# Loading cond and norm once, behind x, and spreading cond over the upper partitions with a product

## The chip, the cores and the metric

The kernel runs on all eight cores of one Trainium2 chip. Each core computes 8 of the 64 batch rows and reads its own copy of all the weights; no core talks to another. The metric is the device time in microseconds of the slowest core.

## The reference

x is (64, 64, 256), cond is (64, 64). Two layers follow each other, and both take their conditioning from cond:

```
scale = cond @ norm_w.T + 1                         # one vector of 256 per batch row
h = x * scale[:, None, :] * rsqrt(mean(x*x) + eps)
val, gate = split(h @ up_w.T)                       # 2 x 1024
h = val * gelu(gate)
x1 = act_quant(h) @ weight_quant(down_w).T + x      # rounded to 8 bits, to three levels
dWd = 0.1 * (cond @ Wdd.T + bdd)                    # 128 x 256 for each batch row
dWu = 0.1 * (cond @ Wdu.T + bdu)                    # 256 x 128 for each batch row
out = x1 + relu(x1 @ (Wd + dWd).T + bd) @ (Wu + dWu).T + bu
```

So cond enters twice: through norm_w into the scale, and through the two large generator matrices Wdd and Wdu, which are most of the bytes.

## The kernel before

A core's 512 tokens are four tiles of 128 rows. The instructions of each engine stand in one fixed, hand-written order, and semaphores tie the engines together.

**Loads.** SyncE (SP) issues all loads from one queue, in the order of lines 210 to 221: cond and norm (`cond_norm_sb`), the first of four pieces of up_w (`load_up(0)`), x, the bias row, the other three pieces of up_w, generator chunks 0 and 1, the shared rows, down_w, then chunks 2 to 15. The generators are 16 chunks of 1 MB in 7 slots; from chunk 7 on an issue waits until TensorE has finished the portion that used its slot (line 202). The last chunk comes in three pieces (lines 206 to 208).

**cond and norm.** The host stacks two equal copies of [cond.T, norm_w.T] (64 rows of 8 + 256 numbers each) into 128 rows. The upper copy of norm is not used; that of cond is, since `cond_blocks` (128 x 32) must hold cond in rows 0 to 63 of columns 0 to 7 and again in rows 64 to 127 of columns 8 to 15, times 0.1, with zeros elsewhere. With this block matrix one product makes the generated weights of two column halves at once (`make_portion`, line 600).

**The order at the start.** TensorE (PE) runs 16 warm-up products on a tile of ones, waits for cond and norm, makes the two scale products into `bank_y` (lines 671 to 674), runs 44 more warm-up products, waits for x, turns its four tiles (`turn_x`, line 567), spreads the bias row (line 682) and begins the up products (`up_product`, line 549). VectorE (DVE) clears cond_blocks and places cond (`place_cond`, line 371), adds 1 to the scale (`make_scale`, line 387), makes the low part of the first block of up_w (`low_up_block`, line 169), then multiplies the turned x tiles by the scale (`scale_x`, line 393) and splits off their low parts (`low_h`, line 400). ScalarE (ACT) splits the up weights (`high_up`, line 279), takes mean squares of x (line 284) and rounds h (`high_h`, line 309); its `high_up(1)` stands behind `high_h(1)`, and that waits for scale_x. Each up product is three passes, low times high, high times low, high times high (lines 562 to 564). GpSimd (POOL) makes the ones, the identity `ident` and its bf16 copy `ident_b` (lines 230 to 239), then one low block.

**Later.** PE alternates up products, portions of generated weights (`make_portion`, line 612 in the profile) and the down projection; VectorE turns the portions, POOL and VectorE add the shared weights. The adapter's two products end the kernel: the last output columns need the last chunk, so behind its landing come its portions, their turning, the last up products, an addition and a store.

Of the kernel before, what the change touches and what calls it, by code (L numbers as in the profile page):

```python
# [13 lines left out]
P = 128  # L14
BATCH, SEQ, D, C = 64, 64, 256, 64
# [5 lines left out]
K = D // P  # L21
# [17 lines left out]
DELTA = 0.1  # L39
EPS = 1e-6  # L40
TINY = 1e-5
WARM = (16, 44)
KEEP_WARM = (2, 3)

LAST_PIECES = ((0, 8), (8, 4), (12, 4))
# [13 lines left out]
def build(nc, x_rows, cond_norm, up_w, down_w, gen_w, shared_rows, up_bias, out):  # L59
    with ExitStack() as ctx:  # L60
        def sb(name, shape, dt=F32):
            return ctx.enter_context(nc.sbuf_tensor(name, shape, dt))

        def sem(name):
            return ctx.enter_context(nc.semaphore(name))


        x_in = sb("x_in", [P, TILES, D])
        cond_norm_sb = sb("cond_norm_sb", [P, LOCAL + D])
        cond, norm = cond_norm_sb[:, 0:LOCAL], cond_norm_sb[0:C, LOCAL:LOCAL + D]  # L70
        cond_blocks = sb("cond_blocks", [P, TILE])
        scale_t = sb("scale_t", [P, K, LOCAL])
        up_hi = sb("up_hi", [P, PIECES, K, HALF], F32R)
# [14 lines left out]
        weight_sum = sb("weight_sum", [P, 3])  # L88
        ident = sb("ident", [P, P])
        ident_b = sb("ident_b", [P, P], BF16)  # L90
        ones = sb("ones", [P, P])
        dense = sb("dense", [P, HALF], BF16)
        x1 = sb("x1", [P, TILES, D])
# [13 lines left out]
        with ExitStack() as start:  # L107
# [31 lines left out]
            sem(n) for n in ("cleared", "cond_cleared", "identf_made", "identity_made", "ones_made",  # L139
                             "numbers_made", "table_loaded"))  # L140
        cond_placed, scale_ready, scale_made = sem("cond_placed"), sem("scale_ready"), sem("scale_made")
        up_hi_made, up_lo_gpsimd, up_lo_vector = sem("up_hi_made"), sem("up_lo_gpsimd"), sem("up_lo_vector")
        weights_summed, weights_total, weight_steps, down_q_made = (
            sem(n) for n in ("weights_summed", "weights_total", "weight_steps", "down_q_made"))
# [49 lines left out]
        @block.sync  # L194
        def _(sp):
            def load_up(n):
                sp.dma_start(up_raw[:, n], up_w[n]).then_inc(up_in[n], 16)  # L197

            def load_chunk(c):
                slot = c % SLOTS  # L200
                if c >= SLOTS:
                    sp.wait_ge(portion_made, c - SLOTS + 1)
                if c < CHUNKS - 1:
                    sp.dma_start(chunk[:, slot], gen_w[c]).then_inc(chunk_here[slot], 16)  # L204
                    return
                for (first, steps), here in zip(LAST_PIECES, last_here):
                    piece = slice(first, first + steps)
                    sp.dma_start(chunk[:, slot, piece, :], gen_w[c][:, piece, :]).then_inc(here, 16)

            sp.dma_start(cond_norm_sb[:], cond_norm).then_inc(cond_norm_in, 16)  # L210
            load_up(0)
            sp.dma_start(x_in[:], x_rows).then_inc(x_here, 16)
            sp.dma_start(up_bias_row[:], up_bias).then_inc(up_bias_in, 16)
            for n in range(1, PIECES):
                load_up(n)
            load_chunk(0)
            load_chunk(1)
            sp.dma_start(shared_sb[:], shared_rows).then_inc(shared_in, 16)  # L218
            sp.dma_start(down_raw[:], down_w).then_inc(down_in, 16)
            for c in range(2, CHUNKS):  # L220
                load_chunk(c)
            for g in range(len(GROUPS)):
                sp.wait_ge(out_made, g + 1)
                sp.dma_start(out[:, out_cols(g)], out_sb[:, out_cols(g)]).then_inc(out_stored[g], 16)
            for stored in out_stored:
                sp.wait_ge(stored, 16)

        @block.gpsimd
        def _(pool):
            pool.memset(ones[:], 1.0).then_inc(ones_made, 1)  # L230
            minus_half, eps, one_half, magic = (numbers[:, n:n + 1] for n in range(4))
            for place, value in ((minus_half, -0.5), (eps, EPS), (one_half, 1.5), (magic, ROUND)):
                pool.memset(place, value).then_inc(numbers_made, 1)
            pool.memset(ident[:], 0.0).then_inc(cleared, 1)
            pool.wait_ge(cleared, 1)
            pool.affine_select(out=ident[:], in_=ident[:], compare_op=ALU.not_equal, fill=1.0, base=0,
                               pattern=[[-1, P]], channel_multiplier=1).then_inc(identf_made, 1)
            pool.wait_ge(identf_made, 1)
            pool.tensor_copy(ident_b[:], ident[:]).then_inc(identity_made, 1)

            def inverse_rms(pair):
                tiles = slice(pair * PAIRS, (pair + 1) * PAIRS)
                v, guess, sq, fix, r = (rms[:, n, tiles] for n in range(5))
                of_tiles = lambda number: number.to_broadcast([P, PAIRS])
                pool.wait_ge(squared, (pair + 1) * PAIRS)
                for n, (result, one, other, op) in enumerate((
                        (v, meansq[:, tiles], of_tiles(eps), ALU.add), (guess, v, of_tiles(minus_half), ALU.pow),
                        (sq, guess, guess, ALU.mult), (sq, sq, v, ALU.mult), (fix, sq, of_tiles(minus_half), ALU.mult),
                        (fix, fix, of_tiles(one_half), ALU.add), (r, guess, fix, ALU.mult))):
                    if n:  # L250
                        pool.wait_ge(rms_steps, pair * RMS_STEPS + n)
                    pool.tensor_tensor(result, one, other, op).then_inc(rms_steps, 1)  # L252

            for n, k in LOW_ON_GPSIMD:
                low_up_block(pool, n, k, up_lo_gpsimd)


            pool.wait_ge(numbers_made, 3)
            inverse_rms(0)
            inverse_rms(1)  # L260

            for q in range(DOWN_CHUNKS):
                place_portion(pool, q, placed_gpsimd)


            pool.wait_ge(up_bias_made, 1)
            for t in range(TILES):
                pool.wait_ge(x1_made, t + 1)
                for k in range(K):
                    cols = slice(k * P, (k + 1) * P)  # L270
                    pool.tensor_tensor(x1_biased[:, t, cols], x1[:, t, cols], up_bias_sb[:, cols], ALU.add  # L271
                                       ).then_inc(x1_biased_made, 1)
            for q in range(DOWN_CHUNKS, len(PORTIONS)):
                if q not in PLACED_ON_VECTOR:
                    place_portion(pool, q, placed_gpsimd)
# [93 lines left out]
        @block.vector  # L369
        def _(dve):  # L370
            def place_cond():
                dve.memset(cond_blocks[:], 0.0).then_inc(cond_cleared, 1)
                dve.wait_ge(cond_norm_in, 16)
                dve.wait_ge(cond_cleared, 1)
                for k in range(K):
                    rows = slice(k * C, (k + 1) * C)
                    dve.tensor_scalar(cond_blocks[rows, k * LOCAL:(k + 1) * LOCAL], cond[rows, :], DELTA, None,
                                      ALU.mult).then_inc(cond_placed, 1)

            def make_base():  # L380
# [6 lines left out]
            def make_scale():  # L387
                dve.wait_ge(scale_ready, 1)
                dve.tensor_scalar(scale_t[:].rearrange("p k b -> p (k b)"), bank_y[:, 0:K * LOCAL], 1.0, None,
                                  ALU.add).then_inc(scale_made, 1)  # L390
                dve.wait_ge(scale_made, 1)
# [89 lines left out]
                                  ALU.add).then_inc(out_made, 1)  # L481

            dve.memset(dense[:], 1.0).then_inc(dense_made, 1)  # L483
            place_cond()
            make_scale()
            low_up_block(dve, *LOW_ON_VECTOR[0], up_lo_vector)
            scale_x(0)
            scale_x(1)
            low_h(0)
# [58 lines left out]
        def _(pe):  # L548
# [114 lines left out]
            def warm(products):  # L663
                for _ in range(products):
                    pe.matmul(banks[0][:, 0:P], dense[:, 0:P], dense[:, 0:P], start=True, stop=True)  # L665

            pe.wait_ge(dense_made, 1)
            warm(WARM[0])
            pe.wait_ge(ones_made, 1)
            pe.wait_ge(cond_norm_in, 16)  # L670
            for k in range(K):
                last = pe.matmul(bank_y[:, k * LOCAL:(k + 1) * LOCAL], norm[:, k * P:(k + 1) * P], cond[0:C, :],
                                 start=True, stop=True)
            last.then_inc(scale_ready, 1)
            warm(WARM[1])
            pe.wait_ge(identf_made, 1)
            pe.wait_ge(x_here, 16)
            for t in range(TILES):
                turn_x(t)
            pe.wait_ge(up_bias_in, 16)  # L680
            pe.wait_ge(scale_made, 1)
            pe.matmul(up_bias_ps, ones[0:1, :], up_bias_row[:], start=True, stop=True).then_inc(up_bias_spread, 1)
            up_product(0, 0)
            pe.wait_ge(h_scaled, TILES)
            up_product(0, 1)
            pe.wait_ge(cond_placed, K)
            make_portion(0)
            up_product(1, 0)
            pe.wait_ge(identity_made, 1)
# [108 lines left out]
```

## Time and profile before

| | us |
|---|---|
| median of 3 runs | 75.2 (74.94 to 75.67) |
| the profiled execution | 75.13 |
| its span on the slowest core (core 0) | 73.4 |
| spans of the other cores | 72.0 to 73.0 |
| PE busy / DVE / ACT / POOL on core 0 | 64.8 / 44.7 / 30.0 / 22.8 |

The time is that of the whole execution, the span runs from the first to the last instruction of a core. Times in the rows are microseconds from the start of the span. In a row of the timeline the first number is the start, the second the length from the first to the end of the last of the merged instructions (x4 means four of them), and the bracket names the idle time before it and what ended it. PEld is TensorE's loading of weights, SPq SyncE's queue. In rows of windows each engine has its busy time and its count of instructions. A matmul in plain f32 shows as two passes.

### The profile page before, as it was taken

The numbers are of one execution on the slowest core, as the hardware profiler recorded it, in microseconds if no ns is written. First come the engines' busy times: TensorE is split into PE (matmuls) and PEld (weight loads), VectorE is DVE, ScalarE is ACT, GpSimd is POOL, SyncE is SP. The second block draws the span as 40 slices with busy tenths as digits, with TensorE's granted clock in tenths as the row PEclk, the third lists the DMA queues.
The fourth block names the chain that finished last, engine by engine and source line by source line (L and its number), as shares of the span: only waits on it lengthen the run. The fifth ranks groups of instructions, "written<-read, shape, count | busy, mean of one in ns | idle before, by whom it ended". The sixth has DMA issues, their size and how long they took to land.

```text
span 73.4 us, 1365 instructions; the slowest of 8 cores (72.0 to 73.4 us)
## 1 busy us (share of the span) xinstructions
PE 64.8 (88%) x496; PEld 41.9 (57%) x497; DVE 44.7 (61%) x88; ACT 30.0 (41%) x52; POOL 22.8 (31%) x48
## 2 busy tenths in 40 slices
PE   2899999997999998999999999899999919958940
PEld 2799966672688384574837464644957105613530
DVE  2010379899949694377899695975824553075940
ACT  5204399893085169958770348542222000000000
POOL 5100748971003304012080400266970120400060
PEclk9999999999999999999999999999999999999999
DMA  0989989999899999999999999999999999987331
GB/s 5 141 223 293 284 266 366 351 250 346 302 340 326 353 375 335 340 326 344 326 339 366 353 335 348 339 326 348 344 375 331 304 331 375 322 262 294 118 107 36
DMA packets 4329, 21.72 MB, mean 296 GB/s; under 512 B 481, under 2 KB 994, under 8 KB 2274
## 3 DMA queue, kind: packets, MB, share of 16 engines
q1 hardware_dynamic: 4322, 21.63, 90.0%
q8 instruction: 4, 0.07, 0.4%
q14 instruction: 3, 0.02, 0.1%
HBM read 21.11 MB, written 0.52 MB: 295 GB/s over the span
## 4 chain that ended last, share of the span: by engine, by line
DMA 53%; PE 21%; DVE 9%; SPq 8%; issue 3%; ACT 2%; DVEq 0%
DMA chunk<-in_gen_w 53%; PE bank_g L612 7%; PE bank L562 4%; PE bank L564 3%; PE bank L563 3%; SPq L197 3%; DVE columns L472 2%; DVE quant L431 2%; ACT hid L316 2%; DVE peak L417 2%; PE bank_t L578 2%; SPq L204 2%; PE bank L589 1%; DVE last_columns L468 1%; SPq L218 1%
## 5 line engine op out<-in xcount | busy, mean ns | idle before, releaser
L191 POOL TENSOR_TENSOR w<-columns,base 128x256 f32<-128x256 f32 (+2 forms) x13 | 11.0, 852 | 39.6 <-DVE columns L472 26.7
L612 PE MATMUL bank_g<-chunk,cond_blocks 128*32 128x512 f32 (+1 forms) x128 | 16.2, 583 | 3.4 <-DMA chunk<-in_gen_w 3.4
L472 DVE STREAM_TRANSPOSE columns<-bank_g 128x512 f32<-128x512 f32 x15 | 10.7, 712 | 9.2 <-PE bank_g L612 9.0
L562 PE MATMUL bank<-up_hi,h_lo 128*128 128x512 f32 x32 | 13.3, 415 | 0.2
L564 PE MATMUL bank<-up_hi,h_hi 128*128 128x512 f32 x32 | 12.5, 392 | 0.0
L563 PE MATMUL bank<-up_lo,h_hi 128*128 128x512 f32 x32 | 12.5, 391 | 0.0
L296 ACT ACTIVATE gelu<-bank,rms 128x512 f32<-128x512 f32 x8 | 5.5, 688 | 7.9 <-PE bank L564 7.9
L562 PEld LDWEIGHTS bank<-up_hi,h_lo 128*128 128x128 f32 x32 | 6.0, 188 | 4.2 <-issue 2.5
L409 DVE TENSOR_TENSOR hid<-gelu,bank 128x512 f32<-128x512 f32 x8 | 5.5, 684 | 4.5 <-ACT gelu L296 2.6
L665 PE MATMUL bank<-dense 128*128 128x128 bf16 x60 | 6.7, 311 | 1.5 <-DVE dense L483 1.5
L612 PEld LDWEIGHTS bank_g<-chunk,cond_blocks 128*32 128x32 f32 x128 | 2.7, 108 | 8.1 <-DMA chunk<-in_gen_w 4.7
L665 PEld LDWEIGHTS bank<-dense 128*128 128x128 bf16 x60 | 6.2, 149 | 1.5 <-DVE dense L483 1.5
L564 PEld LDWEIGHTS bank<-up_hi,h_hi 128*128 128x128 f32 x32 | 6.0, 188 | 1.4
L563 PEld LDWEIGHTS bank<-up_lo,h_hi 128*128 128x128 f32 x32 | 6.0, 188 | 1.0
L282 ACT CAST up_hi<-up_raw 128x512 fp32r<-128x512 f32 x8 | 4.6, 617 | 4.5 <-DMA up_raw<-in_up_w 4.5
L171 DVE TENSOR_TENSOR up_lo<-up_raw,up_hi 128x512 fp32r<-128x512 f32 x7 | 4.6, 687 | 2.9 <-ACT up_hi L282 2.8
L303 ACT COPY quant_t<-bank_t 128x512 bf16<-128x512 bf16 x8 | 4.3, 588 | 4.9 <-PE bank_t L578 4.9
L316 ACT ACTIVATE hid<-hid,numbers,peak 128x1024 f32<-128x1024 f32 x4 | 4.9, 1234 | 0.2 <-DVE peak L424 0.2
L417 DVE TENSOR_REDUCE peak<-hid 128x1 f32<-128x1024 f32 x4 | 4.9, 1220 | 0.1
L252 POOL TENSOR_TENSOR rms<-rms,numbers 128x2 f32<-128x2 f32 x6 | 3.6, 594 | 0.5
L271 POOL TENSOR_TENSOR x_biased<-x,up_bias_sb 128x128 f32<-128x128 f32 x8 | 3.6, 482 | 0.0
L578 PEld LDWEIGHTS bank_t<-ident_b,quant 128*128 128x128 bf16 x32 | 1.8, 98 | 3.0 <-issue 2.5
(82 smaller groups left out, 74.8 us busy)
## 6 DMA issues: line engine op xcount, KB each, us to landing
chunk<-in_gen_w SPq DMA_DIRECT2D x15, 1024.0 KB, 20.9
up_raw<-in_up_w SPq DMA_DIRECT2D x4, 512.0 KB, 8.7
down_raw<-in_down_w SPq DMA_DIRECT2D x1, 1024.0 KB, 19.8
shared_sb<-in_shared_rows SPq DMA_DIRECT2D x1, 512.5 KB, 16.7
x_in<-in_x_rows SPq DMA_DIRECT2D x1, 512.0 KB, 7.2
chunk<-in_gen_w SPq DMA_DIRECT2D x1, 512.0 KB, 16.1
chunk<-in_gen_w SPq DMA_DIRECT2D x2, 256.0 KB, 16.3
out<-out_sb SPq DMA_DIRECT2D x1, 256.0 KB, 2.9
```

The source lines that it names most:

```text
L171: engine.tensor_tensor(up_lo[:, n, k, :], up_raw[:, n, k, :], up_hi[:, n, k, :].bitcast(F32), ALU.subtract).then_inc(made, 1)
L191: engine.tensor_tensor(w1[:, matrix, :, :, cols], made.rearrange("p n (k b) -> p b k n", k=K), shared, ALU.add).then_inc(placed, 1)
L296: act.activation(gelu[:, half, :], gate_ps[half][:], ACT.Gelu, scale=rms[:, 4, t:t + 1]).then_inc(gelu_done, 1)
L316: act.activation(values, values, ACT.Identity, scale=peak[:, t, 3:4], bias=magic).then_inc(hid_rounded, 1)
L409: dve.tensor_tensor(hid[:, t % 2, half * HALF:(half + 1) * HALF], gelu[:, half, :], val_ps[half][:], ALU.mult).then_inc(hid_made, 1)
L417: dve.tensor_reduce(top, values, AX.X, ALU.max, apply_absolute_value=True).then_inc(peak_steps, 1)
L472: dve.transpose(columns[:, q % COPIES, cols], portion_ps[q][:, cols]).then_inc(portion_turned, 1)
L562: pe.matmul(bank[:], lo, up_hi[:, piece, k, :], start=(k == 0), stop=False)
L563: pe.matmul(bank[:], hi, up_lo[:, piece, k, :], start=False, stop=False)
L564: last = pe.matmul(bank[:], hi, up_hi[:, piece, k, :], start=False, stop=(k == K - 1))
L612: last = pe.matmul(portion_ps[q][own, 0:steps * TILE], cond_blocks[:], chunk[:, slot, first:first + steps, own], start=True, stop=True, ti ...
L665: pe.matmul(banks[0][:, 0:P], dense[:, 0:P], dense[:, 0:P], start=True, stop=True)
```

## The change

The host's layout stays, with both copies, but only the first 64 rows are loaded, into a tile of 64 partitions, and the load is issued third, behind the first piece of up_w and x. POOL makes `twice`, two 64 x 64 identities side by side. PE runs its 60 warm-up products in one piece, turns x, and only then makes the two scale products; a third product, `twice` against cond, gives cond in rows 0 to 63 and again in rows 64 to 127 of 8 more columns of `bank_y`. VectorE clears cond_blocks at once, makes the first low block, waits for the scale, and places cond from bank_y instead of from the loaded tile. PE's waits for the ones, and for cond_placed, now stand ahead of the bias product.

```diff
-WARM = (16, 44)
+WARM = 60
...
-        cond_norm_sb = sb("cond_norm_sb", [P, LOCAL + D])
-        cond, norm = cond_norm_sb[:, 0:LOCAL], cond_norm_sb[0:C, LOCAL:LOCAL + D]
+        cond_norm_sb = sb("cond_norm_sb", [C, LOCAL + D])
+        cond, norm = cond_norm_sb[:, 0:LOCAL], cond_norm_sb[:, LOCAL:LOCAL + D]
...
+        twice = sb("twice", [C, K, C])
...
-            sp.dma_start(cond_norm_sb[:], cond_norm).then_inc(cond_norm_in, 16)
             load_up(0)
             sp.dma_start(x_in[:], x_rows).then_inc(x_here, 16)
+            sp.dma_start(cond_norm_sb[:], cond_norm[0:C]).then_inc(cond_norm_in, 16)
             sp.dma_start(up_bias_row[:], up_bias).then_inc(up_bias_in, 16)
...
             pool.wait_ge(identf_made, 1)
+            for k in range(K):
+                pool.tensor_copy(twice[:, k, :], ident[0:C, 0:C]).then_inc(twice_made, 1)
             pool.tensor_copy(ident_b[:], ident[:]).then_inc(identity_made, 1)
...
             def place_cond():
-                dve.memset(cond_blocks[:], 0.0).then_inc(cond_cleared, 1)
-                dve.wait_ge(cond_norm_in, 16)
                 dve.wait_ge(cond_cleared, 1)
                 for k in range(K):
                     rows = slice(k * C, (k + 1) * C)
-                    dve.tensor_scalar(cond_blocks[rows, k * LOCAL:(k + 1) * LOCAL], cond[rows, :], DELTA, None,
+                    dve.tensor_scalar(cond_blocks[rows, k * LOCAL:(k + 1) * LOCAL],
+                                      bank_y[rows, K * LOCAL:(K + 1) * LOCAL], DELTA, None,
                                       ALU.mult).then_inc(cond_placed, 1)
...
             dve.memset(dense[:], 1.0).then_inc(dense_made, 1)
+            dve.memset(cond_blocks[:], 0.0).then_inc(cond_cleared, 1)
+            low_up_block(dve, *LOW_ON_VECTOR[0], up_lo_vector)
+            make_scale()
             place_cond()
-            make_scale()
-            low_up_block(dve, *LOW_ON_VECTOR[0], up_lo_vector)
             scale_x(0)
...
             pe.wait_ge(dense_made, 1)
-            warm(WARM[0])
-            pe.wait_ge(ones_made, 1)
-            pe.wait_ge(cond_norm_in, 16)
-            for k in range(K):
-                last = pe.matmul(bank_y[:, k * LOCAL:(k + 1) * LOCAL], norm[:, k * P:(k + 1) * P], cond[0:C, :],
-                                 start=True, stop=True)
-            last.then_inc(scale_ready, 1)
-            warm(WARM[1])
+            warm(WARM)
             pe.wait_ge(identf_made, 1)
             pe.wait_ge(x_here, 16)
             for t in range(TILES):
                 turn_x(t)
+            pe.wait_ge(cond_norm_in, 16)
+            for k in range(K):
+                pe.matmul(bank_y[:, k * LOCAL:(k + 1) * LOCAL], norm[:, k * P:(k + 1) * P], cond[:],
+                          start=True, stop=True)
+            pe.wait_ge(twice_made, K)
+            pe.matmul(bank_y[:, K * LOCAL:(K + 1) * LOCAL], twice[:].rearrange("c k n -> c (k n)"), cond[:],
+                      start=True, stop=True).then_inc(scale_ready, 1)
+            pe.wait_ge(ones_made, 1)
             pe.wait_ge(up_bias_in, 16)
             pe.wait_ge(scale_made, 1)
+            pe.wait_ge(cond_placed, K)
             pe.matmul(up_bias_ps, ones[0:1, :], up_bias_row[:], start=True, stop=True).then_inc(up_bias_spread, 1)
             up_product(0, 0)
             pe.wait_ge(h_scaled, TILES)
             up_product(0, 1)
-            pe.wait_ge(cond_placed, K)
             make_portion(0)
```

## Rows read from the trace of the kernel before

**Rows 1.** Spans and clocks of three of the eight cores.
```profile
core 0: 73.4 us, clock 1.000
core 1: 72.0 us, clock 1.000
...
core 4: 73.0 us, clock 1.000
```

**Rows 2.** The page's 40 slices of core 0: DMA share in tenths.
```profile
DMA  0989989999899999999999999999999999987331
```

**Rows 3.** Windows of core 0; the last columns: granted clock, DMA share, GB/s.
```profile
2.00:6.00 4.00, 3.75 (x32) 3.49 (x31) 0.51 (x3) 0.22 (x2) 0.10 (x1) 1.00 0.92 191
...
20.00:65.00 45.00, 42.70 (x306) 25.70 (x305) 28.87 (x53) 19.63 (x28) 13.42 (x18) 1.00 1.00 339
```

**Rows 4.** The page's chain that ended last, by engine.
```profile
DMA 53%; PE 21%; DVE 9%; SPq 8%; issue 3%; ACT 2%; DVEq 0%
```

**Rows 5.** PE's waits on core 0 (us, times, longest), then two from the timeline.
```profile
PE bank_g L612 <- DMA chunk<-in_gen_w: 3.4, 4, 1.6
...
60.44 1.06 PE L612 MATMUL bank_g<-chunk,cond_blocks 128*32 128x512 f32 x8 [1.64 <-DMA chunk<-in_gen_w]
...
66.34 1.06 PE L612 MATMUL bank_g<-chunk,cond_blocks 128*32 128x512 f32 x8 [1.06 <-DMA chunk<-in_gen_w]
```

**Rows 6.** PE's waits on core 4: us, times, longest.
```profile
PE bank_g L612 <- DMA chunk<-in_gen_w: 3.0, 3, 1.3
```

**Rows 7.** DMA issues of core 0: KB each, median us to landing.
```profile
chunk<-in_gen_w SPq DMA_DIRECT2D x1, 512.0 KB, 16.1
...
cond_norm_sb<-in_cond_norm SPq DMA_DIRECT2D x1, 132.0 KB, 2.7
```

**Rows 8.** SyncE's queue on core 0, its first issues: start, us, what.
```profile
0.74 0.38 SPq L210 DMA_DIRECT2D cond_norm_sb<-in_cond_norm  x1
1.18 0.42 SPq L197 DMA_DIRECT2D up_raw<-in_up_w  x1
1.65 0.42 SPq L212 DMA_DIRECT2D x_in<-in_x_rows  x1
```

**Rows 9.** A quarter of a microsecond on core 0, columns as in rows 3.
```profile
3.75:4.00 0.25, 0.25 (x2) 0.25 (x3) 0.09 (x1) 0.00 (x0) 0.00 (x0) 1.00 0.00 0
```

**Rows 10.** The front of core 0, all engines: start, us, what, idle before.
```profile
1.81 0.29 POOL L239 CAST ident_b<-ident 128x128 bf16<-128x128 f32 x1
...
3.59 0.99 PE L672 MATMUL bank_y<-cond_norm_sb 64*128 64x8 f32 x4 [0.25 <-DMA cond_norm_sb<-in_cond_norm]
...
4.52 4.79 PE L665 MATMUL bank<-dense 128*128 128x128 bf16 x44
4.62 0.17 DVE L389 TENSOR_SCALAR scale_t<-bank_y 128x16 f32<-128x16 f32 x1 [0.78 <-PE bank_y L672]
...
8.85 0.42 ACT L288 ACTIVATE square<-x_in 128x256 f32<-128x256 f32 x1 [1.19 <-DMA x_in<-in_x_rows]
...
9.14 0.61 PE L570 MATMUL bank_g<-ident,x_in 128*128 128x128 f32 x4
...
9.57 0.76 DVE L395 TENSOR_TENSOR h_all<-bank_g,scale_t 128x256 f32<-128x256 f32 x2 [1.62 <-PE bank_g L570]
...
10.11 0.69 PE L682 MATMUL bank_y<-up_bias_row,ones 1*128 1x256 f32 x2
...
10.94 0.50 PE L562 MATMUL bank<-up_hi,h_lo 128*128 128x512 f32 x1
```

**Rows 11.** PE's pace and clock: warm-up on core 7, the end of core 5.
```profile
5.00:6.00 1.00, 1.00 (x12) 1.00 (x10) 1.00 0.94 283
7.00:7.50 0.50, 0.50 (x12) 0.50 (x10) 1.00 1.32 338
...
68.75 0.67 PE L645 MATMUL bank_t<-last_columns,down_relu 128*64 128x32 f32 x16
...
70.50:71.00 0.50, 0.00 (x0) 0.00 (x0) 0.00 (x0) 0.00 (x0) 0.00 (x0) 0.59 0.44 129
```

More of the change, by code:

```diff
@@ L141, in build @@
         cond_placed, scale_ready, scale_made = sem("cond_placed"), sem("scale_ready"), sem("scale_made")
+        twice_made = sem("twice_made")
         up_hi_made, up_lo_gpsimd, up_lo_vector = sem("up_hi_made"), sem("up_lo_gpsimd"), sem("up_lo_vector")
```

## The prediction

> **What bounds the kernel now.** I read the cores first [rows 1]: core 0 ends last with 73.4 us, core 4 follows with 73.0, and an odd one, core 1, has 72.0. The profiled execution took 75.13 us, so 1.73 us lie around the span; it is 0.07 us under the median of 75.2. Next the page's slices [rows 2]: the DMA engines stand at 8 or 9 tenths from the second slice to the 37th, and no engine is so even. From 20 to 65 us core 0 moves 339 GB/s at a DMA share of 1.00, from 2 to 6 us only 191 [rows 3]. The chain of waits gives 53% to DMA [rows 4]. TensorE (PE) is busy most of the time, but its waits say who is late at the end: PE waits 3.4 us in all for generator chunks, 1.64 of it at 60.44 and 1.06 at 66.34, which leaves 0.7 earlier [rows 5]. So near the end PE is ahead of the loads, the stream of loads sets the end, and what follows the last chunk is a fixed tail. Core 4 is the same picture with 3.0 us, the longest 1.3 [rows 6].
>
> The stream is not held back by chunk slots. The last chunk's first piece lands 16.1 us after its issue [rows 7], which at 339 GB/s is more than five megabytes queued ahead of it; an issue that comes 2 us later changes no landing. So two numbers decide: how much earlier the stream of loads ends, and whether PE keeps its lead.
>
> **The loads.** Gone are the lower-half rows of the cond_norm load: 132.0 KB becomes 66.0, 67,584 bytes less, and at 339 GB/s that is 0.20 us of the stream [rows 3, 7]. On SyncE the load moves from first to third place; up_raw is issued at 0.74 instead of 1.18 and x at about 1.2 instead of 1.65, and everything from the up_bias row on keeps its issue time, since the same three issues stand ahead of it [rows 8]. POOL's queue issues no load. What the order gives the stream is bounded below by 0 (it begins with the first issue either way, and is then bound by the engines) and above by 0.44 us (the first big load begins 0.44 us earlier). Beside it there is a hole: on core 0 the DMA engines stand still from 3.75 to 4.00 us [rows 9], although up_raw and x are issued by 2.07 [rows 8]. What makes it I can't tell from the trace; it may go, and I put up to 0.4 us on that with the slow quarters around it, or it may stay. I take it to stay, take 0.10 us for the order (the stream is busy, so nearer to the lower end), and have 0.30 us. Bounds: 0.00 and 0.20 + 0.44 + 0.4 = about 1.0 us.
>
> **The front of the compute, core 0** [rows 10]. Before: the scale products ran at 3.59 to 4.58, when there was nothing else to do; scale_t was done by 4.8; x had landed by 8.85; PE turned it from 9.14, after the last warm-up product; scale_x started at 9.57 and the first up product at 10.94, 1.37 us behind it. Now:
> - The 60 warm-up products run in one piece from about 1.5 us. At the 0.105 us of before (44 from 4.52 to 9.14) they end at 7.8 and no longer hold up the turning of x.
> - x lands some 0.45 us earlier, at 8.4 (its issue comes 0.45 earlier, and 135 KB less stand ahead). cond lands about 0.2 us behind it (66 KB at 339 GB/s). PE turns the four tiles from about 8.5 in the 0.97 us of before (9.14 to 10.11), until 9.45. cond is there by then, so the new wait for it costs nothing; queued behind it on PE is everything else, so if cond came 1 us later, the front would be 1 us later.
> - Three products instead of two, six passes instead of four. Bounds: 0.25 us each, as the four in 0.99 us at the early pace, 1.5 us in all; or 0.12 us each, as the eight passes of the x tiles, 0.73 us. PE is then at the pace of the x tiles, so I take 0.73 and some 0.15 for the end of the last one: scale_ready at 10.35.
> - VectorE: make_scale 0.17, two place_cond pieces like it 0.34, and about 0.2 for the semaphores between; scale_x starts at 11.05 instead of 9.57. Queued behind these waits on VectorE are all scale_x, low_h and the other six low_up blocks; ScalarE's high_h and with it high_up(1) wait for scale_x, and PE for both.
> - So the front is 1.5 us later on core 0 (2.1 with the dear products).
> - POOL's two copies of 64x64 cost at most the 0.29 us of the 128x128 cast each, and are over before 3 us; its next work waits for ScalarE's split of the first up_w piece, and PE wants the doubled identity at 9.4. The memset and the first low_up block only move ahead of waits. Cost nothing.
>
> The 1.5 us are paid from PE's waits for loads, 3.4 us on core 0 and 3.0 on core 4 [rows 5, 6], less the 0.30 by which the loads come earlier. That covers it: the front's delay is off the path, and the waits for chunks become shorter. Without this cover each microsecond of it would be one of the time. The odd cores end over a microsecond before core 0 [rows 1], so they may lose that much before it counts.
>
> **The clock.** PE now idles in the front, some 0.6 us before the bias product and about 1.1 us before the first up product. The granted clock reads 1.00 from the start, but the warm-up products run at the pace of 1.2 GHz at first (12 in a microsecond) and of 2.4 GHz later (12 in half of one) [rows 11]. At the end, core 5's last products begin at 68.75 and run 0.67 us, and the granted clock is down to 0.59 in the half microsecond from 70.5, some 1.2 us after PE stopped [rows 11]. So a gap of such a size after thin products can cost the clock. The Trainium skill (TensorE: Matmul & The Clock Gate, section What's actually happening) has the clock fall only after an idle stretch; by it the front, in which PE works in between, would keep 2.4 GHz, and the time is the forecast's. By the row of core 5 it may fall, and rival 3 stands.
>
> **Sum.** 75.13 - 0.30 = 74.83 us for this execution; put on the median, 74.9 us. That is within 1% (0.75 us, about what a measurement of this kernel can tell from no change).
>
> **Rivals.**
> 1. The loads end no earlier: the first load only changes places with another, and the 0.20 us are lost in the slow start. For it: 191 GB/s at a share of 0.92 from 2 to 6 us [rows 3], so time goes there that bytes don't explain. Against it: 339 GB/s at full share later, where fewer bytes are less time. 75.2 us; the change then does nothing for the time.
> 2. The hole at 3.75 us goes with the small first load, and the order gives its full 0.44: 0.20 + 0.44 + 0.2 to 0.4 = 0.85 to 1.0 us. For it: the hole follows on the landing of cond_norm, 0.74 + 2.7 = 3.4 us [rows 7 to 9]. Against it: other loads are queued by then. 74.2 to 74.35 us.
> 3. PE loses its lead, the slower side. In the front's gaps the clock falls to 1.2 GHz, and the up products run at half pace until it is back. Price: on core 0 the slow pace lasted from 4.52 through the last warm-up product at 9.1, 4.6 us, half of it lost, 2.3 us [rows 10]. With 1.5 to 2.1 of the front that is 3.8 to 4.4 us. It decides from the point at which PE is more than 3.1 us late on core 0 (2.7 on core 4) at the chunk after 66 us. Core 4: 73.0 - 0.3 + 1.1 to 1.7 = 73.8 to 74.4; core 0: 73.4 - 0.3 + 0.7 to 1.3 = 73.8 to 74.4. With 1.73 around it and 0.07 to the median, 75.6 to 76.2; a second fall would add as much again. For it: core 5's fall. Against it: the up products of the front wait for VectorE and ScalarE part of the time anyway, so half a pace loses less than half.
>
> **How the numbers follow.** Forecast 0.55 (its own range 74.6 to 75.2), rival 1 0.15, rival 2 0.15, rival 3 0.15. Faster by over 1% is below 74.45: rival 2 and a little of the forecast, 0.17. Slower by over 1% is above 75.95: the upper part of rival 3 and a second fall, 0.10. Within: 0.73. The range runs from rival 2's 74.2 to 75.9, the middle of rival 3; some 0.15 lie outside.
>
> **What would show it.** Right: the first load issued is up_raw at 0.74; ScalarE takes x 0.3 to 0.5 us earlier; the first up product comes at 12 to 13 us; PE's wait at chunk 12 goes from 1.64 to about 0.5 us and some wait at chunk 14 stays; the last chunk pieces land 0.2 to 0.5 us earlier. Rival 1 shows the last pieces at the same time, rival 2 an even DMA share from 2 to 6 us. Rival 3 shows up products at half their pace and no wait for chunks at 60 and 66 us. Wrong altogether would be a scale_ready that comes only after 12 us because cond lands late.

## The result and the profile after

The changed kernel takes 75.83 us (median of 22 runs, 75.36 to 77.96), the kernel before, run beside it, 75.68 us (74.88 to 77.52). The ratio is 1.0064, 95% interval 1.0036 to 1.0093: slower by some 0.6%, where the sum of the prediction had 0.3 us less. Ratios and means here leave out the executions in which one half of the chip is disturbed; medians are over all of them.

The profiled execution took 75.78 us. Its cores, span and granted clock [rows 1]:

```profile
core 0: 73.4 us, clock 0.946
core 1: 73.9 us, clock 0.946
core 2: 72.5 us, clock 0.988
core 3: 73.3 us, clock 0.977
core 4: 72.9 us, clock 0.977
core 5: 72.0 us, clock 0.998
core 6: 72.4 us, clock 0.996
core 7: 73.8 us, clock 0.977
```

Core 0 is where it was. Cores 1 and 7, which had 72.0 and 72.1 us before, now end last. The page of core 1, the granted clock in 40 slices and the chain by engine [rows 4]:

```profile
PEclk9999995555999999999999999999999999999996
...
PE 62%; DVE 13%; DMA 10%; ACT 6%; issue 5%; SPq 1%; DVEq 0%
```

Before, DMA had 53% of the chain and PE 21%. On core 1 the loads no longer set the end: PE does, and four slices of the clock are at half. Windows of core 1, then of core 0; the last three columns are granted clock, DMA share, GB/s:

```profile
11.00:11.25 0.25, 0.25 (x2) 0.18 (x2) 0.25 (x2) 0.00 (x0) 0.17 (x2) 1.00 1.31 393
11.25:11.50 0.25, 0.25 (x2) 0.00 (x0) 0.25 (x1) 0.24 (x1) 0.17 (x2) 0.63 1.13 311
...
12.00:17.00 5.00, 4.82 (x11) 3.84 (x12) 4.74 (x10) 4.91 (x12) 2.56 (x5) 0.50 1.00 343
17.00:18.00 1.00, 1.00 (x4) 0.78 (x3) 0.31 (x2) 0.00 (x0) 0.53 (x3) 0.50 0.93 320
```

```profile
4.75:6.00 1.25, 1.25 (x14) 1.25 (x13) 0.69 (x1) 0.49 (x1) 0.67 (x1) 1.00 0.57 95
```

Core 1's clock falls at about 11.4 us and is at 0.50, 1.2 GHz, to 18 us, while PE is busy nearly all the time. On core 0 it falls at about 10.9 us and is back at 17.6; on cores 3, 4 and 7 it is back by 15 or 16 us, and on 2, 5 and 6 it doesn't fall in the front. The last row is the weak stretch of the stream: it has not gone, it has moved from 3.75 us [rows 9] to 4.75 to 6 us, when most of the first up_raw and of x is there and cond, the bias row and the next up_raw come.

The front of core 0 [rows 10]; start, length, what, idle before:

```profile
7.67 0.61 PE L574 MATMUL bank_g<-ident,x_in 128*128 128x128 f32 x4
...
8.64 0.61 PE L679 MATMUL bank_y<-cond_norm_sb 64*128 64x8 f32 x4
...
9.11 0.36 PE L682 MATMUL bank_y<-cond_norm_sb,twice 64*128 64x8 f32 x2
...
9.51 0.17 DVE L392 TENSOR_SCALAR scale_t<-bank_y 128x16 f32<-128x16 f32 x1 [4.06 <-PE bank_y L682]
9.72 0.36 DVE L379 TENSOR_SCALAR cond_blocks<-bank_y 64x8 f32<-64x8 f32 x2
...
10.11 0.76 DVE L398 TENSOR_TENSOR h_all<-bank_g,scale_t 128x256 f32<-128x256 f32 x2
10.22 0.67 PE L688 MATMUL bank_y<-up_bias_row,ones 1*128 1x256 f32 x2 [0.75 <-DVE cond_blocks L379]
...
11.48 0.79 PE L566 MATMUL bank<-up_hi,h_lo 128*128 128x512 f32 x1 [0.60 <-DVE h_lo L405]
...
12.07 0.63 PE L567 MATMUL bank<-up_lo,h_hi 128*128 128x512 f32 x1
12.50 0.63 PE L568 MATMUL bank<-up_hi,h_hi 128*128 128x512 f32 x1
```

The two idle stretches ahead of the bias product (0.75 us) and the first up product (0.60) are there, and the up products then stand 0.43 us apart (12.07 to 12.50) where they stood 0.23 apart on core 0 before, at full clock. SyncE's queue on core 0 [rows 8]:

```profile
0.74 0.38 SPq L199 DMA_DIRECT2D up_raw<-in_up_w  x1
1.18 0.42 SPq L213 DMA_DIRECT2D x_in<-in_x_rows  x1
1.65 0.52 SPq L214 DMA_DIRECT2D cond_norm_sb<-in_cond_norm  x1
2.21 0.48 SPq L215 DMA_DIRECT2D up_bias_row<-in_up_bias  x1
2.74 1.30 SPq L199 DMA_DIRECT2D up_raw<-in_up_w  x3
```

The load of half as many rows holds the queue longer, 0.52 us; the same load of 128 rows, issued first, took 0.38. PE's waits for chunks [rows 5, 6]: on cores 0 and 1 there is none left. On core 7 there still is, and there the loads are simply late; its waits, then the issue and the landing of the last chunk's three pieces:

```profile
PE bank_g L616 <- DMA chunk<-in_gen_w: 1.6, 2, 1.0
```

```profile
L210 SPq DMA_DIRECT2D chunk<-in_gen_w x3: 328/457/601, 53.0 to 54.0; - x3
...
DMA to landing us min/median/max: 15.0/15.2/15.3
```

The last piece lands at 54.0 + 15.2 = 69.2 us. Read in the same way, that landing lies between 67.4 and 68.8 on the cores of the kernel before. The same lines of core 0:

```profile
L210 SPq DMA_DIRECT2D chunk<-in_gen_w x3: 327/448/655, 53.9 to 54.9; - x3
...
DMA to landing us min/median/max: 12.5/12.7/12.7
```

There the last piece lands at 67.6 us, earlier than on core 0 before (68.8), and yet the core ends at the same 73.4. On the eight cores of the kernel before, the span ends 4.1 to 4.6 us behind the last piece; in the change it is 4.6 on core 7, but 5.8 on core 0 and 5.2 on core 1 (landing at 68.7). So cores 0 and 1 are late for PE and core 7 for its loads: two candidates, and the experiments have to part them.

### The profile page after: what moved, and what is told of

Read it like the earlier page. It is cut to its first block, busy times and chain, and to the rows that moved or that the text cites. A ratio compares the mean times of both kernels' runs of the same rounds, so it can differ in the third digit from the quotient of the medians.

```text
span 73.9 us, 1370 instructions; the slowest of 8 cores (72.0 to 73.9 us)
## 1 busy us (share of the span) xinstructions
PE 65.4 (89%) x499; PEld 42.7 (58%) x499; DVE 44.7 (61%) x88; ACT 29.9 (40%) x52; POOL 22.4 (30%) x50
## 4 chain that ended last, share of the span: by engine, by line
PE 62%; DVE 13%; DMA 10%; ACT 6%; issue 5%; SPq 1%; DVEq 0%
PE bank_g L616 13%; PE bank L566 11%; PE bank L567 10%; PE bank L568 10%; DMA x_in<-in_x_rows 10%; DVE columns L475 3%; ACT down_size L350 3%; PE bank_y L628 3%; PE bank L593 3%; PE bank L628 2%; PE bank_t L582 2%; DVE out_sb L481 2%; ACT hid L320 2%; DVE peak L420 2%; PE bank L645 1%
## 5 line engine op out<-in xcount | busy, mean ns | idle before, releaser
L566 PE MATMUL bank<-up_hi,h_lo 128*128 128x512 f32 x32 | 14.4, 450 | 0.5 <-DVE h_lo L405 0.5
L567 PE MATMUL bank<-up_lo,h_hi 128*128 128x512 f32 x32 | 13.6, 425 | 0.0
L568 PE MATMUL bank<-up_hi,h_hi 128*128 128x512 f32 x32 | 13.5, 422 | 0.0
L566 PEld LDWEIGHTS bank<-up_hi,h_lo 128*128 128x128 f32 x32 | 6.7, 209 | 4.0 <-DVE h_lo L405 1.8
L568 PEld LDWEIGHTS bank<-up_hi,h_hi 128*128 128x128 f32 x32 | 6.7, 210 | 1.6
L567 PEld LDWEIGHTS bank<-up_lo,h_hi 128*128 128x128 f32 x32 | 6.8, 211 | 1.3
L669 PE MATMUL bank<-dense 128*128 128x128 bf16 x60 | 5.0, 264 | 1.5 <-DVE dense L486 1.5
L669 PEld LDWEIGHTS bank<-dense 128*128 128x128 bf16 x60 | 4.8, 123 | 1.5 <-DVE dense L486 1.5
L193 DVE TENSOR_TENSOR w<-columns,base 128x256 f32<-128x256 f32 x5 | 3.3, 656 | 0.5
```

The lines of the kernel that those rows point to most:

```text
L193: engine.tensor_tensor(w1[:, matrix, :, :, cols], made.rearrange("p n (k b) -> p b k n", k=K), shared, ALU.add).then_inc(placed, 1)
L566: pe.matmul(bank[:], lo, up_hi[:, piece, k, :], start=(k == 0), stop=False)
L567: pe.matmul(bank[:], hi, up_lo[:, piece, k, :], start=False, stop=False)
L568: last = pe.matmul(bank[:], hi, up_hi[:, piece, k, :], start=False, stop=(k == K - 1))
```

## The experiments

Three theories went into the first four runs. A: the clock falls in the front's gaps, and PE loses its lead. B: the later front alone makes PE late. C: the new order and load cost. A letter stands for kernels that were measured side by side on one chip. Means below come with two standard errors, differences of means with those of both. Where a ratio to the kernel before and the means differ (f1_after_again, beside which the kernel before has only four times that count) I hold kernels of one letter against each other by the means.

**e1_filled: TensorE kept busy in the gaps.**

```diff
+FILL = (3, 2)
...
+            keep_warm(FILL[0])
             pe.wait_ge(ones_made, 1)
...
+            keep_warm(FILL[1])
             up_product(0, 0)
```

> The changed kernel, with three products on the tile of ones between the scale products and the bias product, and two behind the bias product. Theory A (the clock falls in the front's gaps, and that makes PE late): the granted clock stays at 1.00 from 10 to 20 us on all cores, PE waits for chunks near 60 and 66 us again, ratio to before 0.996 to 1.002. Theory B (the later front by itself makes PE late): ratio 1.004 to 1.008 with the clock at 1.00. Theory C (the new order of the loads is what costs): ratio stays at 1.004 to 1.008, and the last chunk lands later than before.

1.0084 (1.0030 to 1.0139). The clock holds (core 1) and the chunk waits are back (core 3, the last core with 73.6 us):

```profile
12.00:17.00 5.00, 4.92 (x20) 3.49 (x20) 4.72 (x11) 4.85 (x12) 2.62 (x5) 1.00 0.96 322
```

```profile
PE bank_g L617 <- DMA chunk<-in_gen_w: 2.0, 2, 1.3
...
61.08 1.06 PE L617 MATMUL bank_g<-chunk,cond_blocks 128*32 128x512 f32 x8 [1.33 <-DMA chunk<-in_gen_w]
...
66.62 1.07 PE L617 MATMUL bank_g<-chunk,cond_blocks 128*32 128x512 f32 x8 [0.69 <-DMA chunk<-in_gen_w]
```

20 instead of 11 matmuls from 12 to 17 us, PE waits for chunks at 61 and 66 us again, and the time is no better than the change's. A alone falls, and B with it: on core 3 the loads end last.

**e2_half_first: the kernel before with the 64-row load.** It stays first; cond reaches the upper rows through the doubled identity, early.

```diff
-            sp.dma_start(cond_norm_sb[:], cond_norm).then_inc(cond_norm_in, 16)
+            sp.dma_start(cond_norm_sb[:], cond_norm[0:C]).then_inc(cond_norm_in, 16)
...
+            pe.matmul(bank_y[:, K * LOCAL:(K + 1) * LOCAL], twice[:].rearrange("c k n -> c (k n)"), cond[:],
+                      start=True, stop=True).then_inc(scale_ready, 1)
             warm(WARM[1])
```

> The kernel before, but only 64 rows of cond_norm are loaded, still as the first load, and the third product follows the scale products at once, at 4 us. Only the bytes change. If 67,584 bytes are worth their share of the stream (0.20 us): ratio 0.996 to 0.999. If the loads give nothing (rival 1): 1.000 within 0.002. Theories A and B: no fall of the clock in the front, front as early as before, so not slower than before.

1.0067 (1.0019 to 1.0116), with no clock below 0.98 on any core, and PE waits 1.3 to 3.5 us for chunks on every core. Neither branch of the expectation came. So fewer bytes, the old order and a full clock are as slow as the whole change, and the loads set the end. This pointed at the load itself.

**e3_old_loads: the change's compute with the load of before.** All 128 rows first.

```diff
+            sp.dma_start(cond_norm_sb[:], cond_norm).then_inc(cond_norm_in, 16)
             load_up(0)
             sp.dma_start(x_in[:], x_rows).then_inc(x_here, 16)
-            sp.dma_start(cond_norm_sb[:], cond_norm[0:C]).then_inc(cond_norm_in, 16)
```

> The changed kernel with the old load: all 128 rows, issued first; the compute order, the third product included, as in the change. Theories A and B: as slow as the change or slower, ratio 1.005 to 1.010, the clock at 0.50 somewhere between 10 and 18 us. Theory C: ratio 0.998 to 1.002, since the loads are those of before.

One time counts (76.29 us), so there is no ratio; in it the mean clock is below 0.98 on all eight cores. The fall comes with the compute's order, not with the loads. A fourth kernel, e4_no_cond_load, the one before without the load at all, gave no time that can be compared.

**f1_after_again, f2_light_after, f3_light_before: is PE late?** One of the three passes of tile 1's up products is left out, from the change and from the kernel before.

```diff
-                        pe.matmul(bank[:], hi, up_lo[:, piece, k, :], start=False, stop=False)
+                        if t != 1:
+                            pe.matmul(bank[:], hi, up_lo[:, piece, k, :], start=False, stop=False)
```

> The change itself once more, as the measure for the three that run beside it. Expected of every theory: 1.003 to 1.010 of the kernel before; some cores at 0.50 of the granted clock from about 11 us; no waits for chunks on the core of a pair that is behind.

> The change with one of the three passes of tile 1's up products left out (the high part of h against the low part of up_w), which takes PE some 1.8 us of work away ahead of 40 us; nothing of the loads changes. If the change is slower because PE is late (by its front, with the clock or without), PE gets its lead back and the time goes to that of the kernel before or just under it, 0.995 to 1.001, and the waits for chunks near 60 and 66 us are there again on the slow cores. If it is slower because the loads of a pair's late core end later, the time stays at 1.004 to 1.008 although PE waits about 1.5 us more for chunks.

> The kernel before with the same pass left out of tile 1's up products: what less work of PE is worth by itself. If PE has lead enough before, as the prediction had it, 0.998 to 1.002. If PE's work sets the end on some core already before, 0.990 to 0.997, and then the light form of the change is to be held against this one and not against the kernel before.

f1: 75.87 us +- 0.20 (1.0002, 0.9948 to 1.0056). f2: 76.24 +- 0.21 (1.0040, 0.9984 to 1.0096). f3: 76.41 +- 0.34 (1.0058, 0.9969 to 1.0148). Less work for PE doesn't help the change, so PE is not its only limit. f1's own profile says the same of the change itself. The expectation had no waits for chunks on the cores that are behind; core 7, the last one with 73.9 us, has 1.6 us of them, and it ends 4.5 us behind its last piece (54.1 + 15.3 = 69.4), as on the kernel before:

```profile
PE bank_g L616 <- DMA chunk<-in_gen_w: 1.6, 2, 1.1
...
L210 SPq DMA_DIRECT2D chunk<-in_gen_w x3: 327/568/587, 53.1 to 54.1; - x3
...
DMA to landing us min/median/max: 15.0/15.3/15.3
```

By the means the lighter work made the kernel before 1.1 us slower, which no theory expected; the ratio doesn't tell the two apart. Core 0 of f3, the timeline and then windows:

```profile
59.52 1.07 PE L613 MATMUL bank_g<-chunk,cond_blocks 128*32 128x512 f32 x8 [1.87 <-DMA chunk<-in_gen_w]
60.52 1.54 PE L642 MATMUL bank<-w,down_relu 128*64 128x128 f32 x16
```

```profile
60.00:61.00 1.00, 1.00 (x16) 0.49 (x10) 0.35 (x1) 0.00 (x0) 0.00 (x0) 1.00 1.07 344
61.00:62.00 1.00, 1.00 (x13) 0.67 (x9) 0.37 (x1) 0.00 (x0) 0.49 (x1) 0.50 0.91 328
...
64.00:67.00 3.00, 3.00 (x11) 0.32 (x7) 1.06 (x2) 0.00 (x0) 0.00 (x0) 0.50 0.90 261
```

PE is so early that it waits 1.87 us for a chunk; its clock falls to 0.50 from 61 to past 67 us, and that is where nothing is left to make it up: this core has 74.4 us. On other cores of f3 the clock holds and the end is late all the same, which I can't account for. So the light kernels show that PE can also be too early, but they are no clean measure of its lead.

**f4_full_third: the change's order with all 128 rows.**

```diff
-            sp.dma_start(cond_norm_sb[:], cond_norm[0:C]).then_inc(cond_norm_in, 16)
+            sp.dma_start(cond_norm_sb[:], cond_norm).then_inc(cond_norm_in, 16)
```

> The change with all 128 rows of cond and norm loaded, still in third place: the order without the halving. If the halved load costs (its issue held SyncE for 0.53 us against 0.38 with 128 rows, and the loads behind it go out later), this is faster than the change, 0.999 to 1.003, and the up_bias row goes out at 2.1 us. If the front is what costs, this stays with the change at 1.004 to 1.010, and 66 KB more to load make it at most 0.2 us later still.

75.52 us +- 0.16 against f1's 75.87 +- 0.20 on the same chip, 0.35 +- 0.26 less though 66 KB more are loaded. (Its ratio to the kernel before is 1.0075, 1.0014 to 1.0136, where f1's is 1.0002. The two ratios say the reverse of the means; they rest on four times of the kernel before, the means on 11 and 12 of f4 and f1.) Its queue on core 0:

```profile
1.65 0.42 SPq L214 DMA_DIRECT2D cond_norm_sb<-in_cond_norm  x1
2.12 0.33 SPq L215 DMA_DIRECT2D up_bias_row<-in_up_bias  x1
2.50 1.54 SPq L199 DMA_DIRECT2D up_raw<-in_up_w  x3
```

By the means, undoing the halving takes back 0.35 of the change's 0.59 us.

**g2_after_third, g3_full_third_filled, g4_bias_later.** The change; f4 with e1's five products; and the change with the bias row behind the second piece of up_w. (A repeat of f4 beside them, g1_full_third_again, gave one time that counts, 76.65 us: against the theory that the halving costs, as far as one time goes.)

```diff
+            load_up(1)
             sp.dma_start(up_bias_row[:], up_bias).then_inc(up_bias_in, 16)
-            for n in range(1, PIECES):
+            for n in range(2, PIECES):
                 load_up(n)
```

> The change once more, beside the three others: 75.7 to 76.0 us, 1.004 to 1.009 of the kernel before, with cores at 0.50 of the clock from about 11 us.

> All 128 rows in third place, and TensorE kept busy in the front's gaps by five products on the tile of ones, so that its clock holds. If the clock's fall in the front costs what the full load does not, this is 0.1 to 0.3 us under the full load alone and level with the kernel before, 0.998 to 1.001. If chunk waits cover the fall once the loads are right, it is level with the full load alone, 1.001 to 1.004.

> The change with the bias row's load issued behind the second piece of up_w, which then goes out at about 2.2 us instead of 2.74. If the halved load costs because its issue and the bias row's hold SyncE and the stream runs dry behind x, the dry stretch at 4.75 to 6 us gets shorter and the time comes down to that of the full load, 0.2 to 0.4 us under the change. If the cost isn't in the issue, it stays with the change within 0.1 us.

g2: 75.75 us +- 0.31 (1.0035, 0.9991 to 1.0080). g3: 75.02 us +- 0.13 (0.9961, 0.9925 to 0.9998): with all 128 rows and the five products, the reordered kernel is faster than the kernel before, and 0.73 +- 0.33 us faster than the change. In g3's profile the clock holds in the front on seven cores; core 4 is at 0.50 from 12 to 14 us. g4: 76.37 +- 0.39 (1.0127, 1.0075 to 1.0179), 0.62 +- 0.49 slower than the change, although up_raw goes out at 2.22 us. The theory that the dear issue starves the stream has that against it; why the place of a load of 1 KB is worth 0.6 us I don't know.

**h1 to h4: what of the halving costs.** All four have e1's five products. h1 loads 64 rows; h2 all 128; h3 is h2 with SyncE held ahead of the bias row; h4 loads half of the columns of all 128 rows, so that the other columns of norm are zeros and that part of the scale is left out.

```diff
 h3:
+            sp.wait_ge(identity_made, 1)
             sp.dma_start(up_bias_row[:], up_bias).then_inc(up_bias_in, 16)
 h4:
-            sp.dma_start(cond_norm_sb[:], cond_norm).then_inc(cond_norm_in, 16)
+            sp.dma_start(cond_norm_sb[:, 0:132], cond_norm[:, 0:132]).then_inc(cond_norm_in, 16)
```

> The change with TensorE kept busy in the front's gaps (as in e1_filled): the halved load, clock held. If the halving by itself costs, 0.4 to 0.8 us over the same kernel with all 128 rows (h2_full_filled), 1.004 to 1.010 of the kernel before. If it doesn't, within 0.1 us of it.

> All 128 rows in third place, TensorE kept busy in the front's gaps (as in g3_full_third_filled): 0.994 to 1.000 of the kernel before, the best of all if the halving is what costs.

> As h2_full_filled, and SyncE waits for the bf16 identity before it issues the bias row, so that this and all loads behind it go out some 0.4 us later than there (0.24 us is what the halved load's issue cost). If the late issues are what the halving costs, this loses at least as much, 0.3 to 0.8 us over h2_full_filled. If not, it stays within 0.15 us of it.

> As h2_full_filled, but the first 132 of the 264 columns of all 128 rows are loaded, half of the bytes, and the other columns of norm are zeros, so that part of the scale is left out. If 64 partitions are what costs, this is level with h2_full_filled or up to 0.2 us faster, and its issue takes about 0.42 us. If a smaller load in this place costs whatever its shape, it is 0.3 to 0.6 us slower, like h1_half_filled.

| | load | mean, us | ratio to before |
|---|---|---|---|
| before | 128 rows, first | 75.40 +- 0.14 | |
| h1_half_filled | 64 rows, 66 KB | 75.66 +- 0.19 | 1.0005 (0.9963 to 1.0048) |
| h2_full_filled | 128 rows, 132 KB | 75.16 +- 0.15 | 0.9958 (0.9919 to 0.9997) |
| h3_full_filled_held | 128 rows, 132 KB | 75.20 +- 0.23 | 0.9962 (0.9915 to 1.0010) |
| h4_half_columns | 128 rows, 66 KB | 74.94 +- 0.19 | 0.9925 (0.9887 to 0.9962) |

SyncE's queues: h1 on core 3, then h3 and h4 on core 0.

```profile
1.64 0.54 SPq L215 DMA_DIRECT2D cond_norm_sb<-in_cond_norm  x1
2.23 0.55 SPq L216 DMA_DIRECT2D up_bias_row<-in_up_bias  x1
2.82 1.29 SPq L200 DMA_DIRECT2D up_raw<-in_up_w  x3
```

```profile
2.49 0.28 SPq L217 DMA_DIRECT2D up_bias_row<-in_up_bias  x1
2.81 1.30 SPq L200 DMA_DIRECT2D up_raw<-in_up_w  x3
```

```profile
1.65 0.42 SPq L215 DMA_DIRECT2D cond_norm_sb<-in_cond_norm  x1
2.12 0.33 SPq L216 DMA_DIRECT2D up_bias_row<-in_up_bias  x1
```

h3 sends the same up_raw out at 2.81, as late as h1's 2.82, and loses 0.05 us +- 0.28 to h2, where h1 loses 0.50 +- 0.24: the late issues don't explain it. h4 has h1's bytes in 128 rows and is 0.72 us +- 0.26 faster: the 64 partitions are the cost. And h4 is 0.22 us +- 0.24 under h2, with the very 67,584 bytes less that the prediction had put at 0.20: that size, but not told apart from nothing.

**i1_two_halves, i2_two_halves_bare: the bytes halved with 128 rows, and the whole computation.** The host lays cond and one half of norm's columns into each half of the rows; VectorE places cond straight from the load, and one product of norm with the placed cond makes the scale. i2 leaves the five products out.

```diff
-            pe.matmul(bank_y[:, K * LOCAL:(K + 1) * LOCAL], twice[:].rearrange("c k n -> c (k n)"), cond[:],
+            pe.wait_ge(cond_placed, K)
+            pe.matmul(bank_y[:, 0:K * LOCAL], norm, cond_blocks[:, 0:K * LOCAL],
                       start=True, stop=True).then_inc(scale_ready, 1)
...
-        "cond_norm": np.tile(np.concatenate([cond.T, norm_w.T], axis=1), (K, 1)),
+        "cond_norm": np.concatenate([np.concatenate([cond.T, norm_w.T[:, k * P:(k + 1) * P]], axis=1) for k in range(K)]),
```

> The host lays cond and one half of norm's columns side by side in each half of the 128 rows, so 68 KB come in one load of 128 rows in third place; VectorE places cond straight from it, and one product of norm with the placed cond makes the scale, so there is no doubled identity and no third product; five products on ones keep TensorE busy in the front. If 64 partitions were what cost, this takes the gain of h4_half_columns, 0.990 to 0.996 of the kernel before. If the gain there came from the columns left out, it is 0.997 or more.

> As i1_two_halves without the five products. If the clock's fall in the front costs, cores show 0.50 from about 11 us and this is 0.2 to 0.5 us slower than i1_two_halves; the front is some 0.5 us shorter than the change's, so the fall may also stay away, and the two are then level within 0.15 us.

i1: 75.05 us +- 0.35 (0.9971, 0.9915 to 1.0027); i2: 75.07 +- 0.42 (0.9964, 0.9902 to 1.0025); before beside them 75.19 +- 0.20. Neither is told apart from the kernel before, nor from each other. By its ratio i1 falls just on the side of its expectation on which h4's gain came from the columns left out (0.997 or more); the interval covers both sides. So a gain from halved bytes is not shown for a kernel that computes everything; what is shown is that 128 rows with half the bytes lose nothing. And in i2's profile the clock is at half for two to four microseconds on cores 0, 2, 4, 5 and 6; core 4, which ends last:

```profile
11.00:14.00 3.00, 2.86 (x7) 2.28 (x8) 2.74 (x7) 2.91 (x8) 1.68 (x6) 0.50 1.06 324
```

The 0.2 to 0.5 us that the expectation put on such a fall don't show: i2 and i1 differ by 0.02 us +- 0.55. They are not ruled out either. The version measured faster than both kernels is h2, twice (as g3, 0.9961, and h2, 0.9958).

## Why the prediction was wrong

The step that failed first is the one under "The loads": 67,584 bytes less "is 0.20 us of the stream", so that with 0.10 for the order the loads end 0.30 us earlier. The term for the load's shape is missing from it. With 64 partitions instead of 128 the same bytes cost 0.72 us more (h1 to h4), and the halving as a whole loses 0.35 to 0.5 us (f1 to f4, h1 to h2) where it should have given 0.20. What the bytes are worth by themselves is not shown clear of the noise (0.22 us +- 0.24, h2 to h4). In profiles the loss stands at the end of the stream. In most of them cores 0-1, 2-3, 4-5 and 6-7 go in pairs, one ahead and one behind; the last piece on the core that is behind, as a mean of the four pairs, landed at 68.75 us in the change, 68.58 (e1), 69.00 (e2), 68.67 (f1), 69.00 (g2) and 68.70 (h1), and at 68.53 (before), 68.47 (f4), 68.40 (h3), 68.15 (h4) and 68.10 (i2) with 128 rows. Each is one execution, and the two light kernels lie the other way, f2 with 64 rows at 68.53 and f3 with 128 at 68.70, so this goes with the means but doesn't carry them.

What 64 partitions do to the queues stays open. The Trainium skill (DMA: Bandwidth & Descriptors, section The descriptor swizzle) says that in a transfer to 128 partitions each DMA engine writes one port of the on-chip memory. For other shapes it points to another rule of splitting. The records here name no engine, so no run shows whether that is the reason.

The second step that failed, in the traces, is "That covers it: the front's delay is off the path". The front itself was sized well: the three products took 0.83 us on core 0 (8.64 to 9.47; predicted 0.73 and some 0.15), scale_x began 0.64 us behind them (predicted 0.70) and the first up product 1.37 us behind scale_x, as before. It began earlier than I had it, since x came 1.9 us earlier on core 0 instead of 0.45, and on core 1 0.6 us later. But the clock fell, as rival 3 had it. On core 1 it was at half from 11.4 to 18 us, which is at most 3.3 us of lost work where rival 3's price was 2.3 (on core 7 it was some 1.7). Core 1's first up product came at 12.18 instead of 10.02, so it had up to 2.2 + 3.3 us to pay, and no core of the kernel before waits for chunks that long [rows 5, 6]. I had counted on the odd cores' slack of over a microsecond [rows 1]; which core of a pair is behind changes from one execution to the next, so this slack belongs to no core. By the distance from the last piece to the end, PE made core 0 some 1.2 and core 1 some 0.6 us later than their loads did; that execution's core 7, on its loads alone, ended only 0.1 us before core 1. In the two other profiles of the change the last core is late for its loads: it ends 4.5 us behind its last piece, on core 7 of f1 and on core 5 of g2 (74.3 us).

By the rule of the Trainium skill that I weighed (TensorE: Matmul & The Clock Gate, section What's actually happening), a front in which PE works in between would keep its clock. Core 1 turned x and made its products from 8.34 to 10.16, stood idle for 0.75 us, spread the bias row, and the clock fell at 11.4 in the middle of that. So here the measurement decides against the rule as I used it; the rows don't say what the chip looks for.

What each cost is worth in time, as means over the kernel before of the same letter, us:

| | clock falls | five products added |
|---|---|---|
| 64 rows | +0.59 +- 0.42 (f1), +0.43 +- 0.34 (g2) | +0.51 +- 0.35 (e1), +0.26 +- 0.23 (h1) |
| 128 rows | +0.24 +- 0.41 (f4) | -0.31 +- 0.20 (g3), -0.24 +- 0.21 (h2) |
| 128 rows, half the bytes, all computed | -0.13 +- 0.47 (i2) | -0.15 +- 0.40 (i1) |

h1 is e1's kernel once more, on another chip; by its ratio (1.0005) it is level with the kernel before. Down the columns, the 64 rows cost, on three chips: f1 over f4, g2 over g3 (with the products as well) and h1 over h2; e2 shows the loss without any fall of the clock. Across the rows nothing is shown for the clock: with 64 rows the kernels that hold it are about as slow; from f4 to h2 it would be worth 0.5 +- 0.45, but that step crosses chips and rests on four times of the kernel before; and i2 and i1, side by side, are level. On core 3 of f4 the clock is at half from 11 to 17 us, and the core, the last one, still ends 4.5 us behind its last piece (73.4 and 68.9). So the load's shape is a cost by experiment. The fall of the clock and PE's lateness are facts of the traces, and their share of the 0.6% stays open. What comes out with 128 rows and the five products, 0.24 to 0.31 us less than before, is what the rest of the change is worth with those products; I had put 0.10 and at most 0.44 on the order of the loads.

The other points: up_raw was issued at 0.74 as predicted; "everything from the up_bias row on keeps its issue time" was wrong by 0.1 and 0.24 us (2.21 and 2.74; with 128 rows 2.12 and 2.50), without a cost (h3). The hole stayed in kind and moved. cond came too late on core 7 alone, by 0.3 us. Rival 1, loads no earlier, came true for the loads, though by their shape and not by the slow start that it named, and rival 3's clock fell; each was given 0.15, the cases were not exclusive, and the forecast needed both of them to fail. That 75.83 us lies inside 74.2 to 75.9 is luck: the upper end was the price of rival 3, and no term of the sum had the shape of the load.

## What to carry to other kernels

Halving a load's bytes by halving its partitions is not a saving until it is measured: here it lost time, and halving the columns of all 128 rows (h4, i1) did not. Where work is moved into a front, ask not only whether its delay is covered but what PE's gaps do to its clock, and again at the waits near the end: PE may be neither late nor so early that it idles there (core 0 of f3). And take slack from the core that is behind in its pair, not from the core number that was behind in one profile.

## What the runs showed of the hardware

- A load of 64 partitions held SyncE for 0.52 to 0.54 us in third place, one of 128 partitions for 0.42, of 132 or of 66 KB.
- The same 66 KB in 64 rows made the kernel 0.72 us +- 0.26 slower than in 128 rows (h1 against h4, which leaves out part of the scale), and 0.50 +- 0.24 slower than 132 KB in 128 rows (h2), with the rest of the order alike.
- The load of the bias row, 1 KB, moved behind the second piece of up_w, went with 0.62 us +- 0.49 more (g4 against g2). Open.
- The clock fell at 61 us in f3 after a wait of 1.87 us for a chunk, and stayed at 1.2 GHz to past 67 us with PE busy.
- A clock at half from 11 to 14 us and beyond, on five of eight cores of i2, left the time level with i1 (0.02 us +- 0.55).
- The weak stretch of the stream in its first microseconds moved by a microsecond with the order of the loads, but went in no profile: 95 GB/s from 4.75 to 6 us on core 0 of the change.
